# Graph attention on one core: two query blocks with both heads side by side in each bank of a score tile

## What was changed

A bank of a score tile held one head with all four query blocks (500 columns). It now holds two query blocks, and in each block the columns of both heads side by side. The diagonal matrices of both heads lie next to each other already, so one product of 250 columns covers a query block for both heads. A score product of 500 columns becomes two of 250, each written as two pieces of 125 columns that are 250 apart. ScalarE's two passes cover the same 1000 columns as before; the exponential's output, and what the weighing reads of it, follow the new order.

```diff
-        probs = sb("probs", [128, 2, HEADS, SPAN])
+        probs = sb("probs", [128, 2, 2, BLOCKS, 2, ROWS])
...
-                act.activation(probs[0:ROWS, quad % 2, 2 * half:2 * half + 2, :],
+                act.activation(probs[0:ROWS, quad % 2, half, :, :, :].rearrange("p (k j) e n -> p k (j e n)", k=2),
                                tile_ps[t % 2][0:ROWS, :, 0:SPAN], ACT.Exp, scale=SLOPE / ATT ** 0.5
...
                 for e in range(2):
                     h = 2 * half + e
-                    last = pe.matmul(tile_ps[half][:, e, 0:SPAN], k_sb[:, b % 2, h, t * ROWS:t * ROWS + WIDE],
-                                     q_sb[:, chunk % 3, h, 0:SPAN], start=True, stop=True)
+                    for k in range(2):
+                        last = pe.matmul(
+                            tile_ps[half][:, k, 0:SPAN].rearrange("p (j e n) -> p j e n", j=2, e=2)[:, :, e, :],
+                            k_sb[:, b % 2, h, t * ROWS:t * ROWS + WIDE],
+                            q_sb[:, chunk % 3, h, k * HALF:(k + 1) * HALF].rearrange("p (j n) -> p j n", j=2),
+                            start=(e == 0), stop=True, skip_group_check=True)
...
                 for r in range(BLOCKS):
-                    for e in range(2):
-                        last = pe.matmul(tile_ps[half][:, e, r * ROWS:(r + 1) * ROWS],
-                                         pen[:, chunk % 2, r, t * ROWS:t * ROWS + WIDE],
-                                         diag[:, chunk % 2, r, 2 * half + e, :], start=False, stop=True,
-                                         skip_group_check=True)
+                    last = pe.matmul(tile_ps[half][:, r // 2, r % 2 * HALF:(r % 2 + 1) * HALF],
+                                     pen[:, chunk % 2, r, t * ROWS:t * ROWS + WIDE],
+                                     diag[:, chunk % 2, r, 2 * half:2 * half + 2, :].rearrange("p e n -> p (e n)"),
+                                     start=False, stop=True, skip_group_check=True)
...
                     last = pe.matmul(sums_ps[VW * h:VW * h + VW, cols], v_sb[:, b % 2, h, t, :],
-                                     probs[0:ROWS, quad % 2, h, cols], start=(t == 0 and half == 0),
+                                     probs[0:ROWS, quad % 2, h // 2, 2 * half:2 * half + 2, h % 2, :], start=(t == 0 and half == 0),
                                      stop=(t == TILES - 1), tile_position=(0, VW * h), skip_group_check=True)
```

More of the change, by code:

```diff
@@ L91, in gat_kernel @@
             "p (t f) -> p t f", f=F)
-        xT_first = probs[0:F, :, :, :].rearrange("p a h n -> p (a h n)")
+        xT_first = probs[0:F, :, :, :, :, :].rearrange("p a m r e n -> p (a m r e n)")
         parts_first = k_sb[:, 1, :, :].rearrange("p h n -> p (h n)")[:, 0:STEPS * 3 * SPAN].rearrange(
@@ L602, in _ @@
         def _(pe):
+            HALF = SPAN // 2
             pe.wait_ge(const_made, 3)
@@ L679, in tile_mask @@
                 for r in range(BLOCKS):
-                    for e in range(2):
-                        last = pe.matmul(tile_ps[half][:, e, r * ROWS:(r + 1) * ROWS],
-                                         pen[:, chunk % 2, r, t * ROWS:t * ROWS + WIDE],
-                                         diag[:, chunk % 2, r, 2 * half + e, :], start=False, stop=True,
-                                         skip_group_check=True)
+                    last = pe.matmul(tile_ps[half][:, r // 2, r % 2 * HALF:(r % 2 + 1) * HALF],
+                                     pen[:, chunk % 2, r, t * ROWS:t * ROWS + WIDE],
+                                     diag[:, chunk % 2, r, 2 * half:2 * half + 2, :].rearrange("p e n -> p (e n)"),
+                                     start=False, stop=True, skip_group_check=True)
                 last.then_inc(tile_masked, 1)
-            HALF = SPAN // 2
             def weigh(chunk, t, half):
```

## The program it belongs to

```python
def _L0_gnn_ref(h, a, kernel, attention_kernel, attention_kernel_2, bias):
    feats = jnp.einsum('bnf,hfo->bhno', h, kernel)
    f_self = jnp.einsum('bnf,hfd->hbnd', h, attention_kernel)
    f_other = jnp.einsum('bnf,hfd->hbdn', h, attention_kernel_2)
    a_h = a[None]
    scores = jnp.einsum('hbnd,hbdm->hbnm', f_self, f_other)
    masked = a_h * scores
    masked = jnp.where(masked >= 0, masked, 0.2 * masked)
    masked = masked / jnp.sqrt(jnp.float32(ATT))
    masked = masked + jnp.where(a_h == 0, jnp.float32(-1000000000.0), jnp.float32(0.0))
    attn = jax.nn.softmax(masked, axis=-1)
    attn = attn * jnp.where(a_h == 0, jnp.float32(0.0), jnp.float32(1.0))
    ...                                     # attn @ feats, + bias, relu, heads joined

x = _layernorm(x + _L0_gnn_ref(x, adj, ...), axis=-1)
```

## The kernel as it stood

| | |
|---|---|
| time, median of 3 | 4893.46 us (4889.33 to 4894.47) |
| profiled execution: its own time, its span | 4894.22 us, 4892.4 us |
| TensorE products: busy, count | 4761.1 us (97%), 46992 |
| TensorE weight loads: busy | 2314.9 us (47%) |
| ScalarE: busy | 4409.7 us (90%) |
| VectorE: busy | 3217.7 us (66%) |
| GpSimd: busy | 944.2 us (19%) |
| DMA | mean 78 GB/s |
| granted TensorE clock | 0.999 |

### Profiler output for the unedited kernel

How to read it: one execution, slowest core, us unless ns; L and a number is a source line. 1 busy time by engine, 2 the same in 40 slices (tenths; PEclk the granted TensorE clock), 3 DMA queues, 4 the chain that set the end, 5 groups by cost and what they waited for, 6 DMA issues and landing times.

```text
span 4892.4 us, 115577 instructions
## 1 busy us (share of the span) xinstructions
PE 4761.1 (97%) x46992; PEld 2314.9 (47%) x46992; DVE 3217.7 (66%) x10272; ACT 4409.7 (90%) x4689; POOL 944.2 (19%) x929
## 2 busy tenths in 40 slices
PE   6999999999999999999999999999999999999998
PEld 2444444444444444444444444444444444444443
DVE  5666666666666666666666666666666666666661
ACT  0789999899989999999998999998999999999998
POOL 4122112211222112211211112111211122112110
PEclk9999999999999999999999999999999999999999
DMA  5232423242332423233322242232522234223210
GB/s 125 71 99 67 93 59 100 72 90 70 88 78 71 98 69 88 71 81 82 98 64 76 70 107 73 68 80 71 116 73 65 66 99 95 64 59 96 71 41 3
DMA packets 192989, 382.25 MB, mean 78 GB/s; under 512 B 97352, under 2 KB 140360, under 8 KB 192456
## 3 DMA queue, kind: packets, MB, share of 16 engines
q1 hardware_dynamic: 190404, 365.82, 30.5%
q10 hardware_dynamic: 2052, 9.04, 0.8%
HBM read 349.62 MB, written 24.58 MB: 76 GB/s over the span
## 4 chain that ended last, share of the span: by engine, by line
PE 88%; DVE 5%; DMA 3%; issue 1%; ACT 1%; SPq 1%; POOL 0%; ACTq 0%; DVEq 0%; POOLq 0%
PE sums_ps L701 24%; PE tile L681 22%; PE tile L670 20%; PE row L651 19%; DVE unread L508 2%; DMA diag<-shift_parts_sb 2%; SPq L261 1%; PE row L628 1%; PE row L636 1%; ACT tile L441 1%; DMA adj_in<-in_adj 1%; PE row L713 1%; PE row L619 1%; ACT probs L449 0%; DVE shift_rest L535 0%
## 5 line engine op out<-in xcount | busy, mean ns | idle before, releaser
L508 DVE CUSTOM_DVE_ANT_0 unread<-row,pen 125x500 bf16<-125x500 f32 x4608 | 2926.2, 675 | 1369.9 <-PE row L651 1346.9
L441 ACT ACTIVATE tile<-tile 125x1000 f32<-125x1000 f32 x2304 | 2178.1, 987 | 333.1 <-PE tile L670 273.0
L449 ACT ACTIVATE probs<-tile 125x1000 f32<-125x1000 f32 x2304 | 2219.4, 1003 | 133.3 <-PE tile L681 29.4
L681 PEld LDWEIGHTS tile<-diag,pen 128*128 128x128 bf16 x18432 | 1127.8, 98 | 758.4 <-ACT tile L441 449.0
L681 PE MATMUL tile<-diag,pen 128*128 128x125 bf16 x18432 | 1425.8, 219 | 26.4 <-DMA diag<-shift_parts_sb 23.5
L701 PE MATMUL sums_ps<-probs,v_sb 125*32 125x250 f32 x18432 | 1450.1, 386 | 0.7 <-ACT probs L449 0.7
L651 PE MATMUL row<-k_sb,q_sb 128*128 128x500 bf16 x4608 | 1352.3, 378 | 32.1 <-DMA k_sb<-qk_parts 16.8
L670 PE MATMUL tile<-q_sb,k_sb 128*128 128x500 bf16 x4608 | 1360.0, 377 | 18.2 <-ACT probs L449 17.5
L355 POOL TENSOR_SCALAR pen<-adj_in 125x1500 bf16<-125x1500 f32 x384 | 553.9, 1442 | 2896.7 <-PE tile L681 2150.6
L670 PEld LDWEIGHTS tile<-q_sb,k_sb 128*128 128x128 bf16 x4608 | 358.3, 98 | 717.3 <-ACT probs L449 362.3
L701 PEld LDWEIGHTS sums_ps<-probs,v_sb 125*32 125x32 f32 x18432 | 363.1, 108 | 597.6 <-issue 459.4
(11 more groups left out here) (54 smaller groups left out, 690.3 us busy)
## 6 DMA issues: line engine op xcount, KB each, us to landing
adj_in<-in_adj SPq DMA_DIRECT2D x374, 656.2 KB
adj_in<-in_adj SPq DMA_DIRECT2D x374, 76.2 KB
k_sb<-qk_parts SPq DMA_DIRECT2D x240, 93.8 KB, 5.0
q_sb<-qk_parts SPq DMA_DIRECT2D x96, 187.5 KB, 3.4
qk_parts<-parts SPq DMA_DIRECT2D x126, 125.0 KB
adj_in<-in_adj ACTq DMA_DIRECT2D x10, 656.2 KB
q_sb<-qk_parts SPq DMA_DIRECT2D x48, 125.0 KB, 3.9
x_in<-in_x SPq DMA_DIRECT2D x48, 125.0 KB
```

What stands on the lines that cost most here:

```text
L441: act.activation(tile_ps[t % 2][0:ROWS, :, 0:SPAN], tile_ps[t % 2][0:ROWS, :, 0:SPAN], ACT.Prelu, scale=1.0 / SLOPE, alpha=SLOPE).then_inc ...
L449: act.activation(probs[0:ROWS, quad % 2, 2 * half:2 * half + 2, :], tile_ps[t % 2][0:ROWS, :, 0:SPAN], ACT.Exp, scale=SLOPE / ATT ** 0.5). ...
L508: dve.tensor_tensor_reduce(out=unread[:, n % RING, :], in0=row_ps[n % RING][0:ROWS, 0:SPAN], in1=pen[0:ROWS, chunk % 2, r, g * SPAN:(g + 1 ...
L681: last = pe.matmul(tile_ps[half][:, e, r * ROWS:(r + 1) * ROWS], pen[:, chunk % 2, r, t * ROWS:t * ROWS + WIDE], diag[:, chunk % 2, r, 2 * ...
```

## On the chip

The kernel needs nearly the same time, 0.4% less.

| | before | after |
|---|---|---|
| time, median of 6 | 4891.49 us | 4872.71 us (4869.01 to 4873.59) |
| ratio, 95% interval | | 0.996 (0.9947 to 0.9973) |
| profiled execution: its own time, its span | 4894.22, 4892.4 us | 4873.47, 4871.7 us |
| TensorE products: busy, count | 4761.1 us, 46992 | 4743.1 us, 42384 |
| TensorE weight loads: busy | 2314.9 us | 2531.1 us |

The kernel before stands here with six executions, where the first three gave 4893.46 us. The kernel is 18.8 us faster, 0.4%. TensorE's busy time fell by 18.0 us and the span by 20.7 us; no other engine's busy time moved by as much as 2 us. The weight loads, which run beside the products, were busy 216.2 us more, although there are 4608 fewer of them: each product has one, so their count fell with that of the products.

What follows compares the result with a forecast made beforehand. TensorE, busy 97% of the span, was taken to bound the kernel. Mask 20 ns less and scores 8 ns more netted 10 to 15 ns per half tile, 23 to 35 us; counting 27 gave 4866 us, range 4835 to 4897.

Steps and rivals of the forecast that it cites:

- the sum: All terms on TensorE: net 10 to 15 ns for each of 2,304 half tiles, 23 to 35 us saved, 27 counted.
- TensorE bounds the kernel: Where the change acts: TensorE busy 97% of the span, 88% of the chain that ended last, at full clock.
- The mask gives back 20 ns a half tile: Mask products: four of 250 columns take about 0.43 us, eight of 125 took 0.45, some 20 ns less.
- The scores cost 8 ns a half: Score products: four of 250 columns take 0.43 us, two of 500 took 0.42, about 8 ns more.
- fixed piece of about 5 ns per product: TensorE products: a line through 125 columns at 56 ns and 500 at 210 gives 0.41 ns a column plus this.
- Writing in two pieces is free: Score writes to PSUM: the sum gave interleaved writing no time; a cost appeared only as a feared way to slower.
- the strongest way to the other side: Score products: interleaved PSUM writes or repeated key loads cost 20 ns or more each, 140 us net, about 5030 us.
- The first product behind the weighing starts 0.11 us dearer: Scores and masks on TensorE: the start behind the weighing, 0.11 us dearer for both kinds, stays.
- The weighing costs nothing more: Weighing products: same count and columns, only probabilities read in two pieces; no time taken for it.
- ScalarE absorbs little: ScalarE's two passes leave about 0.13 us a tile against 20 to 30 ns given back; most of the sum arrives.

## Afterwards

### Why the prediction had the right direction, and which term was too small

The change makes four mask products of eight, saving TensorE time, and four score products of two, costing it. The prediction was 4866 us (27 us faster than the 4893.46 us known then, range 4835 to 4897); the kernel took 4872.71 us, 18.8 us less than the 4891.49 of before. **The main cause of the outcome is that the mask's saving, 51.9 us of TensorE busy time, was mostly paid back by the scores, 32.1 us, on an engine whose busy time sets the end nearly one for one.** About a third of what the scores cost, 10.6 us, is their write in two pieces, a term that the sum left out. That the forecast is only 7 us off is in part luck: the mask gave back 6 us more than was said, and so hid some of the 14 us that the scores cost more.

- *TensorE bounds the kernel.* Held. Over seven profiled executions of the changed kernel and its variants, and the one of before, the span was always TensorE's busy time plus 127 to 132 us: 4761.1 and 4892.4 before, 4743.1 and 4871.7 after, 4711.4 and 4841.3 with the scores alone put back, 4791.8 and 4919.0 with the mask alone put back.
- *The mask gives back 20 ns a half tile, 46 us in all.* Held, and a little small: 51.9 us, 22.5 ns. With the scores in their old form and the new mask the kernel took 4844.15 us, 44.3 us less than before. Per product saved this is 5.6 ns (51.9 us over 9216).
- *The scores cost 8 ns a half, 18 us in all.* This is the step that failed in size: 32.1 us of busy time, 13.9 ns. With the mask alone put back the kernel took 4920.5 us, 32.0 us more than before. For the split alone the 18 us were nearly right: with each score product written in one piece, four products in place of two cost 21.6 us of busy time and 17.7 us of device time (4861.8 us beside 4844.15 with whole score products, on one chip). The prediction's own fixed piece of about 5 ns per product would have given 10 ns a half, 23 us, and not 8 ns. The rest was not in the sum at all.
- *Writing in two pieces is free* (tacitly in the sum; feared, together with the repeated loads of keys, as the strongest way to the other side, at 20 ns or more each). It is neither, and all that the scores cost is 13.9 ns for the four products of a half and not 80: with each score product written in one piece the kernel took 4862.67 us beside 4873.30 us for the change on the same chip, 10.6 us less, or 1.2 ns a product.
- *The first product behind the weighing starts 0.11 us dearer, for both kinds, and stays so.* Held: the chain after has 0.54 and 0.44 us for the scores, 0.54 and 0.43 for the masks.
- *The weighing costs nothing more.* Nearly: its busy time rose by 3.5 us (1450.1 to 1453.6). It is 1453.2 to 1453.7 in every variant, all of which read the probabilities in the new order. That this order is the cause was not tried alone.
- *ScalarE absorbs little.* It absorbed nothing that can be seen, even at 44.3 us below the time before; its idle time shrank by as much as the kernel did (by 20.3 us with the change). The reading behind this step was loose: of the 273.0 us that ScalarE waits for the scores in the kernel before, 123.4 are one single wait at the start, so they say little of the loop.

The two sides measured alone, 32.0 us more and 44.3 us less, add to 12.3 us less, against 16.8 to 18.8 us for both; the gap is inside the intervals of the ratios, each about 6 us to either side. In TensorE's busy time they add up closer: 30.7 more and 49.7 less make 19.0 less, against 18.0. The kernels with whole scores and with one-piece scores put the mask on wrong columns: they price a step, and neither can stand in for the change.

The Trainium skill, page "TensorE: Matmul & The Clock Gate", section "Back-to-back issue gap", gives two figures for the distance between products. For a product by itself at full clock it is the columns over 2.4 plus 2.5 ns; for a stream of weight loads and products, as this loop is, it gives about 81 ns a product at 128 columns and 131 ns at 512. The second doesn't agree with the trace: on the chain before, eight masks of 125 columns took 0.45 us, 56 ns each, and two scores of 500 took 0.42 us, 210 ns each. The first agrees for 250 columns: 106.7 ns by the formula, and the chain after shows four mask products in 0.43 us, 107.5 ns each. Its 2.5 ns would make the mask's saving 23 us (9216 products less, an estimate from that page) where 51.9 was measured, so for the price of one product more or less, each with a weight load of 128 columns, the measured 4.7 to 6.1 ns of busy time decides.

The weight loads were not the cost that they look like. Their busy time rose by 216 us (2314.9 to 2531.1) while the kernel became faster and their count fell by 4608. The rise is a matter of overlap: a load lasts 97 to 98 ns before and after, but the 18432 mask loads of before, started, like their products, some 56 ns apart, filled 1127.8 us, 61 ns each, and the 9216 of after, some 107 ns apart, filled 795.9 us, 86 ns each. The same page, section "Step-by-step: what each phase is for", says that the next weights load while the present product runs. This trace agrees: products busy for 4743.1 us and loads for 2531.1 us lie together in a span of 4871.7 us. How much of the 4.7 to 6.1 ns is the product's own and how much its load's was not separated, as each product came with one load in all runs.

### What to carry to other kernels

On an engine that is busy all the time, price a regrouping of products by count on both sides, the saved and the added ones, and take the price from sums over the whole page rather than from two-decimal pieces of a chain: here about 4 to 6 ns per product, plus 1 ns for each output written in two pieces. (By device time alone: 3.8 ns from 500 to 250 columns, and 6.4 from 250 to 125, 4920.53 against 4861.8 us over 9216.) A layout that halves the products of one step may double those of another; look for a layout that leaves the other step whole, since the mask side alone was worth 44 us and the scores took more than half of it back. None that keeps the mask on its own columns was found here: both kernels that were faster than the change put it on wrong ones. Busy time of weight loads, and the mean duration of overlapping products, say nothing of what they cost.

### What the runs showed of the hardware

- A product of 250 bf16 columns written to PSUM as two pieces of 125, 250 apart, costs 1.2 ns more than one written in one piece (1391.9 against 1381.3 us over 9216).
- Products of equal count and shape differ a little by place: four masks of 250 columns took 1373.3 us over the run and four one-piece scores 1381.3 us; eight of 125 columns took 1424.2 us as masks and 1437.3 us as scores. The masks stay in one bank for the first half of their products and in the other for the second, while the scores go back and forth; they differ also in their operands, in the start flag and in what they wait for. A change of bank alone doesn't do it: with one-piece scores the second product of a half, in the other bank than the first, and the fourth, in the other bank than the third, start a median of 106 ns behind it in the half that follows row scores, and so does the second mask product behind the first, in the same bank. Which of the others it is was not tried.
- The granted clock was lower at the start of the profiled execution after, a mean of 0.83 and 0.79 in the first two stretches of 100 us against 1.00 before. It stood at 0.50 (the level of 1.2 GHz) from 80 to 140 us, and 0.65 in the 20 us before that; from 40 to 60 us TensorE had been busy for 3.49 us. In the kernel before it was busy for 3.23 us there and the clock stayed at 1.00. Nearly all of it lies ahead of the first score product (132.2 us), and it cost nothing that can be seen: from 100 to 120 us TensorE was busy for 19.80 us with 34 products at either level, beside a VectorE that was busy for all 20.00 us. The stretches of the kernel after (busy us and count of each engine, granted clock, DMA share, GB/s):

```profile
0.00:100.00 100.00, 53.49 (x130) 21.40 (x130) 40.45 (x111) 7.69 (x33) 48.98 (x38) 0.83 0.71 153
100.00:200.00 100.00, 94.79 (x600) 40.66 (x600) 76.65 (x242) 56.76 (x60) 14.95 (x12) 0.79 0.23 56
40.00:60.00 20.00, 3.49 (x15) 2.48 (x14) 1.24 (x3) 0.00 (x0) 0.00 (x0) 1.00 0.95 152
100.00:120.00 20.00, 19.80 (x34) 3.46 (x33) 20.00 (x67) 0.00 (x0) 2.84 (x2) 0.50 0.00 0
```

  and those of the kernel before:

```profile
0.00:100.00 100.00, 54.15 (x129) 21.33 (x129) 39.90 (x109) 7.69 (x33) 48.56 (x37) 1.00 0.71 153
100.00:200.00 100.00, 94.77 (x640) 36.84 (x640) 75.54 (x239) 55.13 (x58) 14.42 (x13) 1.00 0.22 56
40.00:60.00 20.00, 3.23 (x13) 2.17 (x12) 1.28 (x3) 0.00 (x0) 0.00 (x0) 1.00 0.95 149
100.00:120.00 20.00, 19.80 (x34) 3.45 (x33) 20.00 (x67) 0.00 (x0) 3.31 (x3) 1.00 0.00 0
```

  Runs of the change with a mean clock of 0.991 took 4872.30 and 4873.47 us, and those with 0.999 took 4869.01 to 4873.59 us, so the difference is no part of the result.
